# A recommendation tower with on-chip lookups: TensorE's and ScalarE's order in the last two tiles

**Trace summary.** The page is one execution under the profiler, slowest core; times in us unless marked ns, Lnnn a source line. Parts: engine busy times, 40 slices in busy tenths (PEclk is TensorE's granted clock), DMA queues, the critical chain, the costliest instruction groups (busy, mean ns, idle before and its releaser), DMA issues.

```text
span 157.3 us, 3479 instructions
## 1 busy us (share of the span) xinstructions
PE 110.6 (70%) x1552; PEld 92.5 (59%) x1552; DVE 58.0 (37%) x111; ACT 49.8 (32%) x77; POOL 66.6 (42%) x71
## 2 busy tenths in 40 slices
PE   6989894399438969300089468389659987978794
PEld 6856673378336859200078346289549966957682
DVE  0797995954246885111141500080001034000600
ACT  3467774009503990000010103003302440342042
POOL 3777877787783777777200723600720000000000
PEclk9999999759986999955558955857955999999999
DMA  2999569699220112221100110200110000000000
GB/s 62 314 340 354 197 146 338 209 371 286 89 52 17 52 50 54 50 50 50 33 0 4 38 33 6 60 10 0 38 33 4 0 4 4 0 0 4 4 0 1
DMA packets 5363, 13.21 MB, mean 84 GB/s; under 512 B 1518, under 2 KB 1902, under 8 KB 5348
## 3 DMA queue, kind: packets, MB, share of 16 engines
q1 hardware_dynamic: 3300, 8.79, 16.8%
q0 software_dynamic: 2048, 4.20, 9.8%
HBM read 12.98 MB, written 0.00 MB: 83 GB/s over the span
## 4 chain that ended last, share of the span: by engine, by line
another core or an unknown queue 32%; PE 31%; ACT 15%; DVE 12%; issue 6%; DMA 2%; SPq 0%; ACTq 0%; DVEq 0%
PE gram_ps L461 7%; PE mlp_ps L486 6%; DVE onehot L393 6%; PE mlp_ps L509 5%; ACT featT L277 4%; ACT featT L233 3%; ACT table_hi L261 3%; ACT mlp_ps L267 3%; PE mlp_ps L483 3%; DMA small_ids_sb<-in_small_ids 2%; PE tr_ps L447 2%; DVE table_lo L378 2%; PE mlp_ps L548 2%; PE mlp_ps L541 2%
## 5 line engine op out<-in xcount | busy, mean ns | idle before, releaser
L220 POOL DMA_INDIRECT rows<-in_gather_table,row_ids x64 | 65.8, 1029 | 47.4 <-PE tr_ps L447 25.2
L393 DVE TENSOR_SCALAR onehot<-small_ids_sb,row_no 128x512 fp32r<-128x512 int16 (+2 forms) x68 | 33.3, 542 | 26.5 <-remote 16.9
L548 PE MATMUL gram_ps<-onehot,table_hi 128*128 128x512 f32 (+1 forms) x82 | 30.7, 410 | 11.9 <-issue 6.8
L461 PE MATMUL gram_ps<-featT 128*27 128x27 f32 x1024 | 16.9, 207 | 25.4 <-ACT featT L277 13.7
L461 PEld LDWEIGHTS gram_ps<-featT 128*27 128x27 f32 x1024 | 13.4, 119 | 29.8 <-issue 25.4
L548 PE MATMUL gram_ps<-onehot,table_lo 128*128 128x512 f32 (+1 forms) x82 | 29.8, 400 | 1.0 <-DVE table_lo L378 1.0
L548 PEld LDWEIGHTS gram_ps<-onehot,table_hi 128*128 128x128 f32 x82 | 16.9, 206 | 16.8 <-issue 8.5
L233 ACT COPY featT<-tr_ps 128x512 f32<-128x512 f32 (+2 forms) x17 | 9.9, 594 | 37.7 <-remote 24.5
L548 PEld LDWEIGHTS gram_ps<-onehot,table_lo 128*128 128x128 f32 x82 | 16.7, 206 | 4.8 <-DVE table_lo L378 1.7
L347 DVE STREAM_TRANSPOSE gramT<-gram_ps 128x864 f32<-128x864 f32 x4 | 4.3, 1083 | 29.3 <-PE gram_ps L461 29.3
L378 DVE TENSOR_TENSOR table_lo<-table_sb,mlp_ps 128x1024 fp32r<-128x1024 f32 x10 | 12.1, 1215 | 5.6 <-issue 4.3
(11 more groups left out here) (46 smaller groups left out, 84.1 us busy)
## 6 DMA issues: line engine op xcount, KB each, us to landing
table_sb<-in_small_tables SPq DMA_DIRECT2D x8, 512.0 KB
rows<-in_gather_table,row_ids POOLq DMA_INDIRECT x64, 2.5
small_ids_sb<-in_small_ids SPq DMA_DIRECT2D x4, 256.0 KB
w1p_sb<-in_w_pairs SPq DMA_DIRECT2D x1, 702.0 KB
table_sb<-in_small_tables SPq DMA_DIRECT2D x1, 640.0 KB
table_sb<-in_small_tables SPq DMA_DIRECT2D x2, 256.0 KB
w1d_sb<-in_w_dense SPq DMA_DIRECT2D x1, 512.0 KB
w_sb<-in_w SPq DMA_DIRECT2D x1, 512.0 KB
```

Source lines behind the costliest of these rows:

```text
L220: pool.indirect_dma_start(out=rows[:, g % RING, :], out_offset=None, in_=gather_table, in_offset=bass.IndirectOffsetOnAxis(ap=row_ids[:, g ...
L393: nc.vector.tensor_scalar(onehot[:, n % OH, columns], ids_of, row_no[:, k:k + 1], None, ALU.is_equal).then_inc(onehot_made, 1)
L461: last = nc.tensor.matmul(gram_ps[SLOT * j:SLOT * j + F, t % 2, q, 0:F], one_sample, one_sample, start=True, stop=True)
L548: return nc.tensor.matmul(accumulator(j, of), part[:, i % HB, k, :], onehot[:, n % OH, of * COLS[j]:(of + 1) * COLS[j]], start=first, stop ...
```

**Timings so far.**

| | before |
|---|---|
| time, median of 3 runs | 160.63 us (159.57 to 161.37) |
| profiled execution, its own time | 159.09 us |
| its span | 157.3 us |
| PE busy | 110.6 us (70%) |
| ACT busy | 49.8 us (32%) |
| DVE busy | 58.0 us (37%) |

**Task.**

```python
e = jnp.stack([tbl_0[ids[:, 0]], ..., tbl_25[ids[:, 25]]], axis=1)          # 512 x 26 x 128
combined = jnp.concatenate([dense[:, None, :], e], axis=1)                   # 512 x 27 x 128
interactions = jnp.einsum('bfd,bgd->bfg', combined, combined)
z = jnp.concatenate([dense, interactions[:, iu, ju]], axis=1)                # upper triangle: 351 values
h = jnp.concatenate([z, dense], axis=1)                                      # 607 values
h = jnp.maximum(h @ W_top1 + b_top1, 0.0)                                    # 512
h = jnp.maximum(h @ W_top2 + b_top2, 0.0)                                    # 256
y = h @ W_top3                                                               # 1
```

**Change tried.** In TensorE's program, batches 12, 13 and 14 are turned earlier, each ahead of another product or layer, so that one product or layer lies between the turn of a batch and the products that need it. Layer 2 and layer 3 of tile 2 come later, after the second and the third quarter of tile 3's products. The dummies between them (two, and eight named `LATE_WARM`) go; four now stand ahead of the turn of tile 2's pairs, two ahead of the last quarter. In the last tile the second turn of pairs comes ahead of the first part of layer 1. ACT's order of copies follows.

```diff
-    WARM, LATE_WARM = 12, 8
+    WARM = 12
@@ ACT @@
             hidden2(1)
+            features(12)
             result(1)
-            features(12)
+            features(13)
             hidden1(2)
+            features(14)
             hidden2(2)
-            features(13)
             result(2)
-            features(14)
             features(15)
             features(16)
@@ TensorE @@
             layer2(1)
+            turn_rows(12)
             gram_chunk(2, 3)
             layer3(1)
-            turn_rows(12)
             gram_chunk(3, 0)
+            keep_busy(4)
             turn_pairs(2)
+            turn_rows(13)
             layer1(2)
+            gram_chunk(3, 1)
+            turn_rows(14)
             layer2(2)
-            turn_rows(13)
-            gram_chunk(3, 1)
+            gram_chunk(3, 2)
             layer3(2)
-            keep_busy(2)
-            turn_rows(14)
-            gram_chunk(3, 2)
-            keep_busy(LATE_WARM)
             turn_rows(15)
             turn_rows(16)
+            keep_busy(2)
             gram_chunk(3, 3)
             pe.wait_ge(gramT_ready, 2 * LAST)
             for j in range(J1):
                 layer1_dense(LAST, j)
             turn_pairs_chunk(LAST, 0)
+            turn_pairs_chunk(LAST, 1)
             layer1_last(LAST, 0)
-            turn_pairs_chunk(LAST, 1)
             turn_pairs_chunk(LAST, 2)
```

**Forecast.** TensorE was taken as the bound from 124 us to the end. Terms -2.6 - 1.4 + 0.44 + 0.1 - 0.2 and some tenths for warmer starts made about -3.9 us: 160.63 becomes 156.7 us, range 155.3 to 158.8.

**After the run.** New time over old: 0.9701, so faster.

| | before | after |
|---|---|---|
| time, median | 159.12 us (156.35 to 161.37, 10 runs) | 153.88 us (151.34 to 155.72, 10 runs) |
| ratio, 95% interval | | 0.9701 (0.9574 to 0.9828) |
| ratio, timed again on another chip | | 0.9728 (0.9657 to 0.9800), medians 153.93 and 149.88 us |
| profiled execution, its time and span | 159.09 and 157.3 us | 153.72 and 151.9 us |

The median of before is 159.12 us once ten runs are taken, not the 160.63 us of the first three. The kernel became faster: by 5.24 us between the medians of the first comparison and by 4.05 us between those of the second. The intervals leave the size open, from 2.7 to 6.8 us in the first and from 3.1 to 5.3 us in the second. The medians are of all runs and the ratios of the fast ones alone, so the two differ a little.

A forecast was written before the change was run, and what follows sets the result against it.

The forecast's parts named there:

- 160.63 becomes 156.7: Whole kernel: about 3.9 us less than the 160.63 us of before gives 156.7 us.
- warmer starts: TensorE's products: some tenths of a us saved because they start warmer.
- The two waits for ACT: Tile 3's second and third quarter: waits of 0.70 and 0.71 us go, 1.4 us saved.
- the ten late dummies: TensorE's path: eight late dummies, 2.05 us, and two earlier, 0.71 us, go; less overlap, 2.6 us saved.
- the six new ones: Four dummies fall into the wait for tile 2's pairs, two into the last quarter's wait; no time cost.
- turning batch 12 ahead of tile 2's last products: Ahead of tile 2's layer 1: delays the last products and DVE's arranging, adding 0.44 us.
- ACT's result copy ahead of batch 15: ACT's result copy, now just ahead of batch 15, costs about 0.1 us.
- Turning the second part of the pairs ahead of layer 1's first part: Last tile: saves at most the 0.2 us wait ahead of layer 1's second part; the turn waits for DVE.
- The way to the other side: Last tile: lower clock without dummies adds some 5.6 us, about 162.3 us; held unlikely, slower by over 1% 0.04.

**Where the prediction was right, and why the time fell outside its range.**

The prediction added up what the change takes out of TensorE's path in the last two tiles and what it puts in: 3.9 us less, from the 160.63 us then known to 156.7 us, with a range of 155.3 to 158.8 us. The time is 153.88 us: the direction was right, the time is below the range. The miss of 2.8 us has three parts: the base (160.63 us of three runs, 159.12 of ten), 1.5 us; the effect of the change from tile 1's layer 2 to the end (3.9 forecast, 4.38 in the traces), 0.5 us; and the rest of the 5.24 us between the medians, 0.9 us. This rest did not show again in the second comparison (4.05 us), and both intervals hold 4.38 us.

**The main cause.** TensorE works on the last two tiles in program order and sets their time, and the change took 4.4 us out of its path. From the start of tile 1's layer 2 to the end it takes 31.92 us before and 27.54 us after; both repeated on another chip within 0.01 us. Some 2.3 us of it are ten dummy products that stood in the path: with them alone left out of the old order the stretch was 29.59 us, and with ten put back into the new order it rose to 29.85. The other 2.07 us are the order: waits for ScalarE's copies filled with a product or a layer, a turn moved into a wait for VectorE, and an early turn in the last tile.

**The steps that failed.** Two did, one in the base and one in the sum.

The base: the step "160.63 becomes 156.7" took the median of three runs for the time of the kernel, and the range had little room for how far runs differ. Ten runs of the same kernel have a median of 159.12 us (156.35 to 161.37). From there the forecast of 3.9 us less gives 155.2 us, just below the range, while the 4.38 us of the traces taken from 160.63 us would be 156.25 us, inside it. So the base and the spread of the runs put the time outside the range, and the size of the effect alone would not have.

The sum: it had no term for the turn of batch 13 itself. That turn moved from between tile 2's layer 2 and tile 3's second quarter into the time in which DVE copies tile 2's pairs back, where TensorE waits anyway: it starts there at 130.46 us, and layer 1 starts only at 131.47, after a wait of 0.41 us for DVE. So the turn left the path as well, and that is worth its 0.49 us; the prediction had only "some tenths" for warmer starts. The clock was 1.00 there before and after, so nothing could start warmer.

**The two waits for ACT.** The waits ahead of tile 3's second and third quarter were forecast to go, for 1.4 us, 0.70 and 0.71 from the waits alone. They did go, and were worth more. Turn and wait took 1.30 and 1.36 us from the start of the turn to the start of the products in the old order without dummies; a turn with work behind it takes 0.49 us. That is 0.81 and 0.87 us saved, 1.68 together. The row of a turn lasts 0.60 or 0.66 us, but work that needs no copy of it starts 0.49 us behind the turn's start, and a wait forbids this overlap. In the kernel before, the turn of batch 14 starts at 140.49 us, ACT's copy at 141.12, after 0.63 us, the copy takes 0.62 us, and the products start at 141.79. The Trainium skill, "TensorE: Matmul & The Clock Gate", has a like difference: at full clock a single bf16 product with 128 columns takes (398 + 128)/2.4, 219 ns, by its section "Single matmul latency", and the gap from one product to the next is 128/2.4 + 2.5, 56 ns, by its section "Back-to-back issue gap". These traces agree in kind, for fp32: a row of one record lasts 0.27 us, with an end that the profile models, and the records of the dummies follow each other every 0.12 us.

The two terms, 1.68 for the waits and 0.49 for batch 13's turn, make 2.17 us. They show in the piece from tile 2's layer 1 to the last quarter: 11.24 us with the ten late dummies left out of the old order, 9.19 after, a fall of 2.05 us. The other 0.12 us came back in small gaps: what follows layer 1 starts 3.77 us behind its start instead of 3.68, and what follows layer 2 1.88 us instead of 1.84.

**Dummies.** The prediction took 2.6 us for the ten late dummies and held that the six new ones fall into waits. The first is 2.3 us: the two rows of the timeline, 2.05 and 0.71 us, overlap with what follows them by 0.44 us and not by the 0.16 us that was taken off; from record to record it is 0.12 us (20 records, 2.32 us). The second holds: without the six dummies the stretch is 27.51 us instead of 27.54.

**Added time.** The forecast of 0.44 us for turning batch 12 ahead of tile 2's last products came out as 0.43: that turn delays DVE's chain of pairs, and tile 2's layer 1 waits for the end of this chain in both kernels. The 0.1 us for ACT's result copy ahead of batch 15 came out as nothing. Turn to products is 1.32 us in the last quarter, and 1.33 us in the old order without dummies. The copy runs from 139.44 to 139.82 us, and ACT's copies of batches 15 and 16 start only at 139.92, when TensorE's turn lets them go.

**The last tile.** Turning the second part of the pairs ahead of layer 1's first part was forecast at no more than 0.2 us, as DVE ends that wait. Putting it back alone cost 0.39 us (6.71 instead of 6.32 us from the last quarter's products to the last layer 2). Before, two waits for ACT's copies stood there, 0.35 and 0.25 us; now none does, as the chain of waits of after shows (start us, us, what):

```profile
143.48 0.36 DVE pairs L360
143.84 0.04 issue
143.89 0.37 PE gram_ps L474
144.25 0.45 PE tr_ps L486 x4
144.70 0.45 PE gram_ps L486 x4
145.15 0.11 PE gram_ps L474
145.26 0.45 PE tr_ps L486 x4
```

The early turn does wait for DVE, until 143.89 us, and that wait covers ACT's copy of the first part; layer 1 then runs through, also over the copy of the second part. So the forecast had the wait for DVE right, and missed that both waits for ACT end with it.

**Near in part by luck.** Only 0.5 us parts the forecast effect from the measured one because errors of both signs met. The gain was put too low for the turn of batch 13 (by 0.49 us), the two waits (0.28), the last tile (0.19) and the result copy (0.10). Against that it was put 0.28 us too high for the dummies, small gaps took 0.12 us back, and 0.24 us for warmer starts, to which no row belongs, stood in for what was missed.

**The clock.** The way to the other side was that without the dummies the clock would fall to its lower level, 1.2 GHz, in the last tile, for about 162.3 us. It did not: it was granted at 1.00 (2.4 GHz) up to the last product in every kernel, also in the one without any late dummy, whose PE was busy for 21.93 of the 27.51 us. Only there did it fall in this stretch, to 0.84 from 151 us on, behind the last product, which ended at 150.06. What the lower level would have cost in the tail was thus never seen. The Trainium skill, "TensorE: Matmul & The Clock Gate", section "Part 1: The HAM clock gate", says that the throttled state is the default and activity releases it. The traces agree as far as they go: the clock was full as long as there were products in the last two tiles, and in the kernel before it was 0.50 from 70 to 78 us, where PE had nothing to do. The busy share of a stretch does not tell its clock: in the 6 us behind that, PE was busy for 4.70 us and the clock was still 0.51.

**What stays open.** Ahead of tile 1's layer 2 the same instructions took 119.75 to 125.38 us in eight profiles, a spread wider than the change's effect. The mean granted clock does not order them: over that part it lies between 0.77 and 0.83, and it is 0.81 in the profile with 125.38 us and 0.78 and 0.77 in those with 122.75 and 124.49. What makes the difference stays open, and with it whether the change has an effect there, of 0.9 us at most by the second interval.

**What to carry to other kernels.**

A wait on an in-order engine costs more than the idle time in its row: count from the start of the producer to the start of the consumer, and set that against the producer's spacing in a stream (here 1.3 us against 0.49 for four fp32 turns). When work is moved, ask also what becomes of the work itself: a turn that goes into a wait is worth all of its time. A range should hold the spread of the runs behind its base: three runs gave 160.63 us, ten gave 159.12. And when run times spread over more than the effect, cut the traces at an instruction up to which both programs are the same: the pieces behind it repeated within 0.1 us where the times of the same executions lay over 4 us apart.

**What was not expected of the hardware.**

- Runs of one program differed by up to 6.5 us (152.80 to 159.26 us), and the difference seen between two profiles of one program lay ahead of tile 1's layer 2: from there on the two profiles of before took 31.92 and 31.93 us, the two of after 27.54 and 27.55.
- Dummies were not needed to hold the clock in this stretch: with all late ones left out PE was idle for a fifth of the last 27.51 us, in pieces of at most 0.73 us while products were left, and the granted clock was 1.00 up to the last product.
